# A preln HGRN and LoRA-MoE kernel: first chunk in token halves, LoRA activations transposed by VectorE and a trip through memory, another order in the last block

## The diff under test

Three things. In the first block, tiles 0 and 1 are transposed and all three projections of chunk 0 are run on token halves, the first half of two of them ahead of the transposes of tiles 2 and 3; loads and low parts are reordered for it. In all blocks but the last, `hw` is no longer transposed by TensorE: VectorE transposes 32 x 32 squares, ScalarE's queue stores them to memory, two queues load them back as rows, and the high and low parts are taken from there, later; `expert_second` runs four weight halves and then four LoRA products, and `attention_out` takes the banks of the second products in the same order. In the last block one weight half moves ahead of the second transposes, and the last tile's LoRA product, addition and store are made in two column parts.

```diff
@@ -58,6 +58,7 @@
...
     stats_row = nc.dram_tensor("stats_row", [2 * NT, P], F32).ap()
+    hw_rows = nc.dram_tensor("hw_rows", [P, NSQ, P], F32).ap()
...
@@ -139,7 +140,10 @@
...
         def bank_wo(n):
-            return tp[0] if n == NT - 1 else main[(n + 2) % 3]
+            return bank_e2(n)
+        def last_banks():
+            return [bank[QF], bank[QI], bank_e2(0), bank_e2(1)]
...
@@ -227,6 +232,17 @@
...
             stats_bc[:, :, :, :].rearrange("p n s t -> p (n s t)"), outb[:, :, :].rearrange("p n d -> p (n d)"))]
+        hw_flat = hw[:, :, :].rearrange("p n e -> p (n e)")
+        hw_squares = h[:, :, :].rearrange("p n e -> p (n e)")[:, 0:NT * ER]
+        def by_quad(hwT):
+            return hwT[:, :].rearrange("p (n q t) -> p q n t", q=NSQ, n=NT)
+        def hw_strip(r):
+            return hw_flat[r * SQ:(r + 1) * SQ].rearrange("p (q t) -> p q t", q=NSQ), hw_rows[:, r, :].rearrange("(q e) t -> e q t", e=SQ)
...
@@ -277,17 +293,27 @@
...
-            def broadcast_stats(b):
+            def store_stats(b):
...
                     sp.dma_start(stats_row[:, q * SQ:(q + 1) * SQ], stats1T[q * SQ:q * SQ + 2 * NT, :]).then_inc(s_row, 16)
+            def hw_load(b):
+                sp.wait_ge(s_hwrow, 16 * (b.j + 1))
+                for r in range(2):
+                    dst, src = hw_strip(r)
+                    sp.dma_start(dst, src).then_inc(s_hwraw, 16)
+            def broadcast_stats(b):
                 sp.wait_ge(s_row, NSQ * 16 * b.j)
...
-            def store_out(b):
-                for n in range(NT):
+            def store_out(b, tiles=NT):
+                for n in range(tiles):
                     sp.wait_ge(s_ob, NT * b.j + n + 1)
...
@@ -302,17 +328,19 @@
...
             load_group(0)
+            load_group(1)
             load_x_tile(2)
             load_x_tile(3)
-            for g in (1, 2, G1, G2):
+            for g in (2, G1, G2):
                 load_group(g)
             sp.dma_start(gn[:, :], gn_in).then_inc(s_gn, 16)
+            sp.wait_ge(s_wlo_pool, 2)
             load_group(G3)
...
             load_group(G_FFN01)
-            sp.wait_ge(s_wlo, G1)
+            sp.wait_ge(s_wlo, 2)
             load_x(Block(1, 1, 0))
-            sp.wait_ge(s_wlo, G2)
+            sp.wait_ge(s_wlo, 3)
             load_xT(Block(1, 1, 0))
...
@@ -324,14 +352,22 @@
...
                 if nxt is not None:
+                    store_stats(nxt)
+                if prev is not None:
+                    hw_load(prev)
+                if nxt is not None:
                     broadcast_stats(nxt)
...
             flow(step)
-            store_out(LAST)
+            store_out(LAST, NT - 1)
+            for i, cols in enumerate((slice(0, HALF), slice(HALF, D))):
+                sp.wait_ge(s_ob, NT * NBLK + i)
+                sp.dma_start(out[LAST.par, LAST.tb * TOK + (NT - 1) * P:LAST.tb * TOK + NT * P, cols],
+                             x1[:, NT - 1, cols]).then_inc(s_out[1], 16)
             for i in range(2):
-                sp.wait_ge(s_out[i], NBLK * NT // 2 * 16)
+                sp.wait_ge(s_out[i], (NBLK * NT // 2 + i) * 16)
...
@@ -361,8 +397,8 @@
...
                                         ALU.pow).then_inc(s_rstd1, 1)
-                if n == 1:
-                    split_weights(0, 1)
+                if n == 1 or n == 2:
+                    split_weights(n - 1, 1)
...
@@ -511,17 +547,38 @@
...
+            def hw_store(b):
+                act.wait_ge(s_hwsq, b.j + 1)
+                act.dma_start(hw_rows.rearrange("p r t -> p (r t)"), hw_squares).then_inc(s_hwrow, 16)
+            def hw_load(b):
+                act.wait_ge(s_hwrow, 16 * (b.j + 1))
+                for r in range(2, NSQ):
+                    dst, src = hw_strip(r)
+                    act.dma_start(dst, src).then_inc(s_hwraw, 16)
             def hw_hi(b):
-                act.wait_ge(s_hwt, b.j + 1)
-                nc.scalar.activation(hwT_h[:, :], tp[0][:, :], ACT.Copy).then_inc(s_hwhi, 1)
+                act.wait_ge(s_e2, NT * b.j)
+                if b is LAST:
+                    act.wait_ge(s_hwt, 1)
+                    nc.scalar.activation(hwT_h[:, :], tp[0][:, :], ACT.Copy).then_inc(s_hwhi, 1)
+                else:
+                    act.wait_ge(s_hwraw, NSQ * 16 * (b.j + 1))
+                    nc.scalar.activation(by_quad(hwT_h), hw_flat.rearrange("p (q n t) -> p q n t", q=NSQ, n=NT),
+                                         ACT.Copy).then_inc(s_hwhi, 1)
...
             nc.scalar.activation(topw[:, :, 0], minus_half[:, :], ACT.Sigmoid).then_inc(s_table, 1)
-            for n in range(NT):
-                if n < 3:
-                    split_weights(n)
-                first_t1_hi(n)
+            split_weights(0)
+            first_t1_hi(0)
+            first_t1_hi(1)
+            split_weights(1)
+            split_weights(2)
+            first_t1_hi(2)
+            first_t1_hi(3)
...
@@ -572,13 +629,15 @@
...
                     put(now, c)
+                    if c == 3:
+                        hw_store(prev)
                     if moves and c == 1:
...
                     if c == 3:
-                        hw_hi(prev)
+                        hw_load(prev)
                     if moves and c == 1:
...
@@ -730,15 +789,26 @@
...
                 dve.wait_ge(s_wmat, b.j + 1)
-                nc.vector.tensor_tensor(hw[:, :, :].rearrange("p n (e r) -> p n e r", r=R),
-                                        h[:, :, 0:ER].rearrange("p n (e r) -> p n e r", r=R),
-                                        wmat[:, :, :].unsqueeze(3).broadcast_to([P, NT, E, R]),
+                if b is LAST:
+                    dst = hw[:, :, :].rearrange("p n (s e r) -> p n s e r", s=NSQ, r=R)
+                else:
+                    dst = hw_flat.rearrange("p (s n e r) -> p n s e r", s=NSQ, n=NT, r=R)
+                nc.vector.tensor_tensor(dst,
+                                        h[:, :, 0:ER].rearrange("p n (s e r) -> p n s e r", s=NSQ, r=R),
+                                        wmat[:, :, :].rearrange("p n (s e) -> p n s e", s=NSQ).unsqueeze(4).broadcast_to([P, NT, NSQ, E // NSQ, R]),
                                         ALU.mult).then_inc(s_hw, 1)
+                if b is not LAST:
+                    dve.wait_ge(s_hw, b.j + 1)
+                    nc.vector.transpose(hw_squares, hw_flat).then_inc(s_hwsq, 1)
...
                 dve.wait_ge(s_hwhi, b.j + 1)
-                nc.vector.tensor_tensor(hwT_l[:, :], tp[0][:, :], hwT_h[:, :].bitcast(F32),
-                                        ALU.subtract).then_inc(s_hwlo, 1)
+                if b is LAST:
+                    nc.vector.tensor_tensor(hwT_l[:, :], tp[0][:, :], hwT_h[:, :].bitcast(F32),
+                                            ALU.subtract).then_inc(s_hwlo, 1)
+                else:
+                    nc.vector.tensor_tensor(by_quad(hwT_l), hw_flat.rearrange("p (q n t) -> p q n t", q=NSQ, n=NT),
+                                            by_quad(hwT_h).bitcast(F32), ALU.subtract).then_inc(s_hwlo, 1)
...
@@ -827,15 +897,18 @@
...
             first_norm_stats(0)
-            for n in range(1, NT):
-                first_norm_stats(n)
-                first_norm_apply(n - 1)
+            first_norm_stats(1)
+            first_norm_apply(0)
+            first_norm_apply(1)
+            first_norm_stats(2)
             first_t1_lo(0)
-            first_norm_apply(NT - 1)
-            for n in range(1, NT):
-                first_t1_lo(n)
-            split_weights(1)
+            first_t1_lo(1)
+            first_norm_stats(3)
+            first_norm_apply(2)
             split_weights(2)
+            first_norm_apply(3)
+            first_t1_lo(2)
+            first_t1_lo(3)
             dve.wait_ge(s_zero, 1)
...
@@ -890,8 +963,6 @@
...
                     scan(now, c)
-                    if c == 3:
-                        hw_lo(prev)
                     if is_block(prev, 0) and c == 1:
...
@@ -912,17 +983,22 @@
...
                 partial_sums(now)
-                for n in range(NT):
-                    if nxt is not None and n % 2 == 0:
-                        norm1_centre(nxt, n // 2)
-                    final(prev, n, bank_e2(n))
-                    if nxt is not None and n % 2 == 0:
-                        norm1_apply(nxt, n // 2)
-                    if n == 2:
-                        mean_square(now)
-                        if nxt is not None:
-                            t1_lo(nxt, 0)
+                hw_lo(prev)
                 if nxt is not None:
+                    norm1_centre(nxt, 0)
+                final(prev, 0, bank_e2(0))
+                if nxt is not None:
+                    norm1_apply(nxt, 0)
+                final(prev, 1, bank_e2(1))
+                if nxt is not None:
+                    norm1_centre(nxt, 1)
+                mean_square(now)
+                final(prev, 2, bank_e2(2))
+                if nxt is not None:
+                    norm1_apply(nxt, 1)
```

(82 more changed lines are left out.)

## The program it belongs to

```python
x = x + attn(layernorm(x))        # x: (2, 2048, 512) float32
x = x + ffn(layernorm(x))

def attn(x):                      # Wi, Wf, Wg, Wo: 512 x 512
    i_raw, f_raw, g = x @ Wi, x @ Wf, x @ Wg
    i, a = silu(i_raw) * sigmoid(-f_raw), sigmoid(f_raw)
    o = scan(h[t] = a[t] * h[t-1] + i[t])          # along the 2048 tokens
    rms = o * rsqrt(mean(o * o) + 1e-5)
    return (rms * g_norm_weight * silu(g)) @ Wo

def ffn(x):                       # W 512 x 512, gate_w 8 x 512, A 8 x 16 x 512, B 8 x 512 x 16
    out = x @ W.T
    probs = softmax(x @ gate_w.T)
    topk_w, topk_idx = top_k(probs, 2)             # normalised to sum 1
    wmat = 16 * (weight of each of the 8 experts)  # two are not zero
    h = x @ A.T                                    # 128 LoRA activations of a token
    hw = h * wmat
    return out + hw @ B
```

## The kernel as it stood

| what | before |
|---|---|
| time, median of 3 runs | 522.4 us (522.33 to 522.45) |
| the profiled execution: its time, its span | 522.44 us, 520.6 us |
| TensorE busy (PE) | 514.5 us, 99% |
| VectorE busy (DVE) | 416.4 us, 80% |
| ScalarE busy (ACT) | 281.9 us, 54% |
| GpSimd busy (POOL) | 57.4 us, 11% |
| granted TensorE clock, mean | 0.999 |
| DMA, mean over the span | 65 GB/s |
| chain that ended last | PE 97%, DMA 1%, DVE 1% |
| waits of TensorE in the trace | 1.5 us at the start (GpSimd constants), 0.9 us (first normalised tiles), 0.4 us (last block, second norm) |
| stats_bc<-stats_row (the broadcast load), issue to landing | 3.7 us |

### One profiled run, no edit

One profiled execution on the slowest core, in us unless ns is written; L12 is line 12 of the kernel. 1 busy time (PEld: TensorE's weight loads), 2 busy tenths in 40 slices (PEclk: granted clock), 3 DMA queues, 4 the chain that ended last, 5 costly groups with the idle time before them and its releaser, 6 DMA issues.

```text
span 520.6 us, 7251 instructions
## 1 busy us (share of the span) xinstructions
PE 514.5 (99%) x2598; PEld 440.9 (85%) x2598; DVE 416.4 (80%) x795; ACT 281.9 (54%) x620; POOL 57.4 (11%) x71
## 2 busy tenths in 40 slices
PE   8999999999999999999999999999999999999997
PEld 7888789888898888998888988889888888898887
DVE  7988898698778985899758996689966898778573
ACT  4885245514994159921798209972199613963020
POOL 3211310012000210002100030001200012000110
PEclk9999999999999999999999999999999999999999
DMA  7831040123101240011400214002130120000202
GB/s 262 290 136 42 0 162 0 42 81 119 44 1 41 82 161 1 1 63 62 161 0 2 82 41 161 1 11 93 47 137 1 41 82 0 1 1 2 81 1 81
DMA packets 15796, 34.07 MB, mean 65 GB/s; under 512 B 1680, under 2 KB 1680, under 8 KB 15632
## 3 DMA queue, kind: packets, MB, share of 16 engines
q1 hardware_dynamic: 15760, 33.61, 17.9%
HBM read 25.18 MB, written 8.42 MB: 65 GB/s over the span
## 4 chain that ended last, share of the span: by engine, by line
PE 97%; DMA 1%; DVE 1%; SPq 0%; issue 0%; DVEq 0%
PE psum_m L949 11%; PE psum_m L950 11%; PE psum_m L951 11%; PE psum_f L949 6%; PE psum_i L949 6%; PE psum_i L951 6%; PE psum_i L950 6%; PE psum_f L951 6%; PE psum_f L950 6%; PE psum_g L949 6%; PE psum_g L950 6%; PE psum_g L951 6%; PE psum_t L949 3%; PE psum_t L951 3%; PE psum_t L950 3%; DMA x_seq<-in_x 1%
## 5 line engine op out<-in xcount | busy, mean ns | idle before, releaser
L949 PE MATMUL psum_m<-wffn_h,x2T_h 128*128 128x324 f32 x188 | 59.2, 315 | 0.0
L436 ACT ACTIVATE decay<-psum_f 128x512 f32<-128x512 f32 x32 | 18.7, 583 | 73.3 <-PE psum_f L951 73.2
L950 PE MATMUL psum_m<-wffn_l,x2T_h 128*128 128x324 f32 x188 | 58.3, 310 | 0.0
L951 PE MATMUL psum_m<-wffn_h,x2T_l 128*128 128x324 f32 x188 | 58.2, 310 | 0.0
L949 PE MATMUL psum_f<-xnT_h,wproj_h 128*128 128x512 f32 (+1 forms) x132 | 51.6, 391 | 0.0
L951 PE MATMUL psum_f<-xnT_h,wproj_l 128*128 128x512 f32 (+1 forms) x132 | 51.2, 388 | 0.0
L950 PE MATMUL psum_f<-xnT_l,wproj_h 128*128 128x512 f32 (+1 forms) x132 | 51.1, 387 | 0.0
L949 PE MATMUL psum_i<-xnT_h,wproj_h 128*128 128x512 f32 x128 | 50.6, 396 | 0.0
L949 PE MATMUL psum_g<-xnT_h,wproj_h 128*128 128x512 f32 x128 | 50.6, 396 | 0.0
L950 PE MATMUL psum_i<-xnT_l,wproj_h 128*128 128x512 f32 x128 | 50.6, 395 | 0.0
L951 PE MATMUL psum_i<-xnT_h,wproj_l 128*128 128x512 f32 x128 | 50.6, 395 | 0.0
(11 more groups left out here) (181 smaller groups left out, 1236.2 us busy)
## 6 DMA issues: line engine op xcount, KB each, us to landing
x_seq<-in_x SPq DMA_DIRECT2D x7, 1024.0 KB, 5.4
xT<-in_xT SPq DMA_DIRECT2D x7, 1024.0 KB, 7.6
out<-outb SPq DMA_DIRECT2D x28, 256.0 KB, 2.0
stats_bc<-stats_row SPq DMA_DIRECT2D x7, 512.0 KB, 3.7
x_seq<-in_x SPq DMA_DIRECT2D x4, 256.0 KB, 3.8
x<-in_wo SPq DMA_DIRECT2D x1, 1024.0 KB, 5.5
out<-x SPq DMA_DIRECT2D x4, 256.0 KB, 2.0
x<-in_wproj SPq DMA_DIRECT2D x3, 256.0 KB, 5.2
```

Of the source, the lines that this page charges most:

```text
L436: nc.scalar.activation(decay[:, :], bank[QF][:, :], ACT.Sigmoid).then_inc(s_decay, 1)
L949: nc.tensor.matmul(dst, lh, rh, start=start and t == 0, stop=False)
L950: nc.tensor.matmul(dst, lh, rl, start=False, stop=False)
L951: last = nc.tensor.matmul(dst, ll, rh, start=False, stop=stop and t == len(terms) - 1)
```

## Measured

New time over old: 0.9986, so close to no change.

| what | before | after |
|---|---|---|
| time, median of 21 runs each | 522.15 us (521.70 to 522.50) | 521.21 us (520.22 to 522.86) |
| the profiled execution: its time, its span | 522.44 us, 520.6 us | 522.86 us, 521.1 us |
| TensorE busy | 514.5 us | 512.1 us |
| VectorE busy | 416.4 us | 420.7 us |

The ratio is 0.9986, with a 95% interval of 0.9980 to 0.9993: 0.9 us less by the medians, where 4.3 us were forecast. The profiled execution after is the longest of its 21, and most of what is unusual in it lies behind the last product, as will be seen.

The account below looks back on a forecast made before the run. TensorE, busy 99% of the span, was taken to set the time. 522.4 less 3.0 (steady state), 0.4 (start) and 0.9 (tail) gave 518.1 us, range 516.6 to 520.0.

Parts of the forecast that it names:

- a gain within 0.2%: Whole kernel: a time within 0.2% of before, given a chance of 0.06; faster by over 0.2% had 0.88.
- the three terms: Gains forecast for the steady state, the start and the tail: 3.0, 0.4 and 0.9 us.
- Transposes off TensorE: LoRA stage of seven blocks: removing four transposes and the restart behind them saves 0.43 us each, 3.0 us in all.
- cutting the last two LoRA products in halves costs nothing: LoRA stage: whole and cut products both advance by about 0.75 us, so the cut adds no time.
- The worry about the trip through memory: LoRA stage: replacement activations, after some 7.2 us, must arrive before products at about 169.2; slack called small but positive.
- First chunk: Start of the first block: earlier first products, less added transposes, more pieces and a short wait, gain 0.4 us.
- the first products can leave about 1.5 us before 11.82: Start of the first block: TensorE's first products begin about 1.5 us earlier than at 11.82.
- only TensorE's own instructions, the start and the tail count: Whole kernel: with TensorE busy 99% of the span, only TensorE instructions removed, the start and the tail matter.
- Tail: End of the last block: covering a hole (about 0.6 us) and halving the last addition (about 0.3 us) save 0.9 us.
- the hole of some 0.6 us: Last block, before 500.22: a weight half covers a TensorE hole of about 0.6 us.
- halving the last 0.69 us addition saves about 0.3 us: End of the last block: making the final 0.69 us addition in two parts saves about 0.3 us.
- The strongest way to a slower kernel: Seven LoRA stages: a late memory trip makes TensorE wait 1.6 us each, adding 11.2 us, about 529 us.

## Review

### Why the forecast of 4.3 us missed

The kernel became 0.9 us faster (ratio 0.9986, 0.9980 to 0.9993), not 4.3; a gain within 0.2% had been given a chance of 0.06. The direction was right, and the main cause of the gain is the one named: TensorE sets the pace, and seven blocks no longer transpose the LoRA activations on it. With this part alone the kernel took 520.39 us against 522.40. Two other parts of the change lose time: the new first chunk costs about 1.0 us, and the split of the last store about 0.7 us. So each of the three terms came out smaller than forecast, and one had the wrong sign. Of the 3.4 us that are missing, the first chunk makes up 1.4, the LoRA stage 1.2 and the tail some 0.65.

1. **Transposes off TensorE: forecast 3.0 us, measured about 1.8 (2.0 by the times, 1.1 to 2.3 by their interval).** The step that failed is "cutting the last two LoRA products in halves costs nothing". The 0.43 us of transposes and restart did go in each block. But the two products of 512 columns took 0.74 and 0.70 us for their three matmuls, and cut into 324 and 188 columns they take 0.79 each, as the first matmul behind a 188-column one advances by 0.17 to 0.18 instead of 0.15. I had read 0.75 from the first cut product of a block, which has no such matmul ahead of it. The two products give back 0.14 us and the sums of squares behind them some 0.03; the period of a block fell by 0.26 us (62.58 to 62.32), seven times 1.8 us. The worry about the trip through memory, which replaces the transposes, was unfounded: it took 5.8 us, against 7.2 taken from the statistics' trip, and the low part was ready 1.3 us early.

2. **First chunk: forecast 0.4 us gained, measured about 1.0 us lost.** The step "the first products can leave about 1.5 us before 11.82" was right (10.28), and so, nearly, was the sum up to chunk 1 (0.22 us). What failed is to end the account there, on the premise that only TensorE's own instructions, the start and the tail count. VectorE had no time to spare either: in the trace before, its low part for the second block ended at 61.19, and TensorE took it at 61.24. That is 0.05 us of slack, though no wait was recorded. The change made the first sigmoid 2.5 us later (15.08 to 17.55), as it needs both halves of f; VectorE's fourth scan in the first block was still 0.6 us late, its low part for the second block as much, and TensorE stood for 0.76 us. With the old first chunk put back alone the kernel took 520.14 us, 1.1 us less than the changed kernel; with the last store also whole, the difference between old and new first chunk was 1.0 us. Moving VectorE's late instruction ahead of its neighbour only moved the wait: 0.4 and 0.6 us appeared at the next chunk, and 521.48 us were measured. So TensorE's busy share of 99% hid a second engine close to its limit: VectorE, 80% busy over the whole span, was 92% busy from 50 to 75 us in the trace before.

3. **Tail: forecast 0.9 us gained, measured about 0.25.** Filling the hole of some 0.6 us ahead of the last block's third transposes with a weight half worked: TensorE's last block took 22.14 us, not 22.88. The addition in two parts ends 0.12 us closer to the last product, not 0.3. Together the two gave 0.95 us: with the trip and the last block's products and addition changed, but the old first chunk and one whole last store, the kernel took 519.44 us against 520.39 with the trip alone. And the step "halving the last 0.69 us addition saves about 0.3 us" left out the store, which was cut in parts as well. Its second part is issued 0.5 us behind its first. It lands 2.5 us after its issue in the trace with the split store and the old first chunk, and 4.3 us in that of the changed kernel, where one whole store lands in 2.0. With one whole store for the two parts and all else as in the changed kernel it took 520.47 us, 0.7 us less; with the old first chunk the step from the split store to one whole store was 0.7 us too (520.14 to 519.44). The Trainium skill ("DMA: Bandwidth & Descriptors", section "Anatomy of one DMA — SWDGE (gpsimd) path") puts a fixed cost of about 2.0 us on a transfer, whatever its size, there for transfers issued from GpSimd. The same section of the Trainium skill adds a part that grows with the size, by which 256 KB come to an estimated 2.6 us. For SyncE's stores the traces show 2.0 us in all for 256 KB, below that estimate, and no less for 94 KB: a smaller store did not land sooner.

The terms as measured add up: 1.8 us from the trip, 0.95 from the last block's products and addition, less 1.0 for the first chunk and 0.7 for the split store, is 1.05 us; the medians before and after differ by 0.94. Medians of the kernel before differed by up to 0.5 us from one set of runs to another, so by my estimate no term is better known than some 0.3 us. With both losing parts taken out the kernel took 519.44 us, 3.0 us below the kernel before.

The strongest way to a slower kernel that I named, a late trip, did not happen. What slowed the kernel, a later VectorE behind the first chunk and a second store at the end, was not among the ways to a loss that I named, and the range from 516.6 to 520.0 left no room for them.

### What to carry to other kernels

When the busiest engine has no recorded wait, look for how early its inputs are before moving anything: here an input that ended 0.05 us ahead of its use was a second limit, and a delay of 0.6 us on that other engine came out in full on TensorE. Count a cut product by the pitch from one whole group of matmuls to the next, in the order in which they will stand, not by the first of them. Cutting the last store in parts so that the first may leave sooner pays only if the last part then lands sooner; here 94 KB took 2.5 us from issue to landing where 256 KB took 2.0.

### What the runs showed of the hardware that was not expected

In two traces the last store landed after 4.3 and 3.9 us: those of the changed kernel and of the one with VectorE's neighbours swapped. These two alone have 21 loads of instructions on one queue where all other traces have 20, and the extra one falls among the last stores, from 517.4 to 518.4 us in the first and from 516.7 to 518.3 us in the second. The page of the changed kernel, DMA queues (packets, MB, share):

```profile
q8 instruction: 21, 0.34, 0.3%
```

With the single store, TensorE's program unchanged, and also with the old first chunk and the split store, there were 20, and the last store landed in 2.0 and 2.5 us. In the trace with the neighbours swapped, issuing the two last stores took 2.60 us instead of 0.93. This fits a load of instructions holding up the end, but it was not tried by itself, and why two executions of 21 after ran to 522.8 us is left open. The cost of the split store does not rest on it: with the old first chunk, both the kernel with the split store and the one with a whole store had 20 loads, and they differ by 0.70 us in time and by 0.7 us in the stretch behind the last product.

A second one: VectorE's normalisation of the second tile took 1.48 us in the first chunk after, beside GpSimd's 1.26 us subtraction which began at 6.39, where the first tile's took 0.54 us. In the traces of the other kernels with the new first chunk it took 1.60 and 1.48 us. With the old first chunk it began later in GpSimd's subtraction and took 0.54, 0.57, 0.59 and 1.00 us. In all seven traces it ended 0.28 to 0.29 us after that subtraction had ended, however early it had begun. This fits VectorE being held until GpSimd was done; no run moved GpSimd's instruction to try it. Where the new order puts the two side by side, this step is 0.94 us longer than the first tile's, and TensorE waits 0.80 us for it, up to 7.99:

```profile
6.39 1.26 POOL L393 TENSOR_TENSOR wproj_l<-x,wproj_h 128x512 fp32r<-128x512 f32 x1
6.45 1.48 DVE L896 TENSOR_SCALAR xn<-x_seq,stats 128x512 f32<-128x512 f32 x1 [0.45 <-POOL stats L398]
```

And the start is not repeatable: with the same old first chunk the first product left at 11.82, 11.70, 11.49 and 11.06 us in the traces of four kernels. A comparison of single spans below one microsecond has to take that out.
